# A mixture-of-experts block with four sample stages: one plan of tiles against two, with half of the routing between tiles

**Profiler page.** How to read it: one execution, slowest core, us unless ns; L and a number is a source line. 1 busy time by engine, 2 the same in 40 slices (tenths; PEclk the granted TensorE clock), 3 DMA queues, 4 the chain that set the end, 5 groups by cost and what they waited for, 6 DMA issues and landing times.

```text
span 468.9 us, 8073 instructions
## 1 busy us (share of the span) xinstructions
PE 394.9 (84%) x2458; PEld 347.3 (74%) x2458; DVE 208.7 (45%) x721; ACT 177.7 (38%) x500; POOL 141.4 (30%) x204
## 2 busy tenths in 40 slices
PE   0574353599999999999999999999999999996743
PEld 0534341599999998899899899899799799884432
DVE  3757987011111112263472473373382464367653
ACT  1464421132423324326525525444453363351411
POOL 1795100222322332242243324234233233022110
PEclk9999667599999999999999999999999999998556
DMA  8996124355454465455345354355345434302000
GB/s 299 413 420 216 46 89 173 132 213 203 138 222 165 173 213 176 147 185 193 138 176 174 131 209 174 123 208 187 113 139 204 164 125 156 126 13 90 0 22 22
DMA packets 18328, 76.32 MB, mean 163 GB/s; under 512 B 3566, under 2 KB 5807, under 8 KB 11759
## 3 DMA queue, kind: packets, MB, share of 16 engines
q1 hardware_dynamic: 13678, 62.80, 37.2%
q0 software_dynamic: 4320, 12.33, 7.2%
q10 hardware_dynamic: 288, 0.69, 0.6%
HBM read 66.50 MB, written 9.31 MB: 162 GB/s over the span
## 4 chain that ended last, share of the span: by engine, by line
PE 68%; DVE 15%; DMA 8%; issue 3%; ACT 2%; POOL 2%; SPq 1%; POOLq 0%; DVEq 0%; ACTq 0%
PE ps L806 27%; PE ps L827 25%; DMA late<-returned 6%; PE ps L675 4%; PE ps L846 3%; PE ps L854 3%; PE ps L869 2%; PE ps L877 2%; DVE b_bc L1090 2%; DMA ints<-in_ints 1%; POOL late L419 1%; DVE b_bc L1085 1%; DMA xt<-tokens,row_of 1%; DVE late L1221 1%; PE ps L738 1%
## 5 line engine op out<-in xcount | busy, mean ns | idle before, releaser
L620 ACT ACTIVATE hid_t<-ps,b_col 128x128 f32<-128x128 f32 x312 | 89.0, 368 | 165.2 <-PE ps L806 165.2
L806 PEld LDWEIGHTS ps<-xt_t,w_e 128*128 128x128 f32 x1248 | 146.0, 194 | 5.7 <-issue 2.7
L806 PE MATMUL ps<-xt_t,w_e 128*128 128x128 f32 x1248 | 148.4, 278 | 1.1 <-DVE xt_t L1194 1.1
L827 PE MATMUL ps<-w_sb,hid_t 128*128 x624 | 141.7, 380 | 1.3 <-issue 1.3
L827 PEld LDWEIGHTS ps<-w_sb,hid_t 128*128 128x128 f32 x624 | 115.6, 190 | 16.9 <-issue 2.5
L477 POOL DMA_INDIRECT returned<-y_sb,row_of x39 | 39.0, 1001 | 114.5 <-DVE y_sb L1204 114.5
L472 POOL DMA_INDIRECT xt<-tokens,row_of x39 | 39.3, 1007 | 108.8 <-PE ps L675 107.9
L1194 DVE COPY xt_t<-ps 128x256 f32<-128x256 f32 x39 | 16.6, 425 | 104.6 <-PE ps L675 104.6
L1204 DVE TENSOR_TENSOR y_sb<-ps,b_bc 128x256 f32<-128x256 f32 x39 | 16.5, 424 | 85.6 <-PE ps L827 85.5
L675 PE MATMUL ps<-head,late 128*128 128x128 f32 (+1 forms) x104 | 18.5, 311 | 9.8 <-POOL late L419 4.4
L675 PEld LDWEIGHTS ps<-head,late 128*128 128x128 f32 (+1 forms) x104 | 13.8, 165 | 14.6 <-POOL late L419 4.5
(11 more groups left out here) (210 smaller groups left out, 410.9 us busy)
## 6 DMA issues: line engine op xcount, KB each, us to landing
w_e<-in_w SPq DMA_DIRECT2D x39, 1024.0 KB, 4.9
w_sb<-in_w SPq DMA_DIRECT2D x8, 1024.0 KB, 23.1
late<-returned SPq DMA_DIRECT2D x16, 256.0 KB, 5.8
x_sb<-in_x SPq DMA_DIRECT2D x4, 512.0 KB, 8.2
tokens<-late POOLq DMA_DIRECT2D x4, 512.0 KB, 2.9
out_y<-late SPq DMA_DIRECT2D x16, 128.0 KB
lay<-in_lay SPq DMA_DIRECT2D x1, 1088.0 KB
late<-in_tw SPq DMA_DIRECT2D x1, 1024.0 KB, 8.8
```

Of the source, the lines that this page charges most:

```text
L620: act.activation(hid_t[:, j % 2, c], ps[(HB * j + f) % 3][:, n * P:(n + 1) * P], ACT.Relu, bias=b1_col[:, j % 2, c:c + 1]).then_inc(sm["re ...
L806: ins = pe.matmul(ps[part_no % 3][:, c * P:(c + 1) * P], w1_e[:, j % 2, k, n * P:(n + 1) * P], xt_t[:, j % 2, k], start=k == 0, stop=k == ...
L827: ins = pe.matmul(ps[4][:, 0:D], hid_t[:, j % 2, c], w2_sb[:, ds(e, 1), c, :], start=c == 0, stop=c == FC - 1)
```

**Timings so far.**

| | before |
|---|---|
| median of 3 runs | 466.45 us (465.23 to 467.78) |
| the profiled execution | 470.64 us, span 468.9 us |
| TensorE matmul busy | 394.9 us (84%) |
| VectorE busy | 208.7 us (45%) |
| ScalarE busy | 177.7 us (38%) |
| GpSimd busy | 141.4 us (30%) |
| mean granted TensorE clock | 0.925 |
| the chain that ended last | TensorE 68%, VectorE 15%, DMA 8% |

**Task.**

```python
h = layer_norm(x) * ln_g + ln_b
h = (h - h.mean(1)) * rsqrt(h.var(1) + 1e-8)        # over the tokens of a sample
h = h * gamma(subject) + beta(subject)
probs = softmax(h @ router_w)
gates, idx = top_k(probs, 2); gates /= gates.sum(-1)
hid = relu(h @ exp_w1[e] + exp_b1[e])               # 256 -> 1024, 8 experts
y = sum over the two experts of gate * (hid @ exp_w2[e] + exp_b2[e])
x = x + y
x = layer_norm(up(domain_expert(gelu(down(x)))) + x)
x = rotate(x, theta, phi)
out = silu(scale(t) * sample_norm(x) + shift(t)) @ W_in + b_in
out = silu(scale(t) * sample_norm(out) + shift(t)) @ W_out + b_out
return out + x
```

**Change tried.** The four groups become six units: groups 0 and 1 whole, groups 2 and 3 by samples (`UNITS`). A first plan is made when groups 0 and 1 are routed. It holds only full tiles, at most 128 rows of one expert each, and its first nine (`EARLY`) are run. Units 2 to 5 are turned, styled, routed, ranked and marked in fixed half steps between those tiles (`on`); in half steps 12 to 14 the second plan is made, and tiles 9 to 38 follow it. The tokens of groups 0 and 1 are written twice, to `tokens_early` and `tokens`. The samples open at the half steps in `OPENS`, from 35 on. The root of the variance over time goes from ScalarE (`Sqrt`, and a reciprocal on VectorE) to GpSimd (`pow`). The domain matrices are folded ahead of the first tile. The hidden half tiles use two banks of PSUM in place of three; gathers are issued two tiles ahead in place of three. Some loads change their order, and two are issued at half step 5.

```diff
+EARLY = -(-(2 * GS * TOPK - E * (P - 1)) // P)
+HALF_CELLS = CELLS // 2
+UNITS = ((0, 0, 2), (1, 0, 2), (2, 0, 1), (2, 1, 1), (3, 0, 1), (3, 1, 1))
+LAST = (1, 2, 4, 6)
+TURNED = (0, 0, 2, 5, 2, 2)
...
+OPENS = (35, 41, 47, 53, 59, 65, 71, 79)
+HALVES = OPENS[B - 1] + 18
+def tiles_for(b):
+    return max(EARLY + E, HT * TOPK * (b + 1) + E - 1)
+assert EARLY == 9 and all((OPENS[b] - 1) // 2 >= tiles_for(b) for b in range(B))
...
+        tokens_early = nc.dram_tensor("tokens_early", (NT * P // 2, D), F32, kind="Internal").ap()
...
+            def keep_too(g):
+                sp.wait_ge(sm["back_ready"], LAST[g])
+                sp.dma_start(tokens[GS * g:GS * (g + 1), :].rearrange("(p i) d -> p i d", p=P), h2[:, g]
+                             ).then_inc(kept_too[g], 16)
...
+                if j == EARLY:
+                    sp.wait_ge(sm["plan_ready"], 2)
...
+                on(s, s5=[fetch_late])
...
+            def root_time(q):
+                g, us, _ = unit(q)
+                pool.wait_ge(sm["tstat_done"], q + 1)
+                pool.tensor_tensor(sdt[:, g % 2, 2, :, part_of(us)], sdt[:, g % 2, 1, :, part_of(us)],
+                                   half_u[:, :, part_of(us)], ALU.pow).then_inc(sm["sd_ready"], 1)
+            def keep_tokens(g):
+                pool.wait_ge(sm["back_ready"], LAST[g])
+                rows = (tokens_early if g < 2 else tokens)[GS * g:GS * (g + 1), :]
+                pool.dma_start(rows.rearrange("(p i) d -> p i d", p=P), h2[:, g % 2]).then_inc(kept[g % 2], 16)
...
             def gather_rows(j):
+                if j == EARLY:
+                    pool.wait_ge(sm["plan_ready"], 2)
+                    pool.wait_ge(sm["table_ready"], 2)
+                    for u in range(2):
+                        pool.wait_ge(kept[u], 16 * (NG // 2))
+                        pool.wait_ge(kept_too[u], 16)
                 c = pool.value_load(tile_c[0:1, j:j + 1], min_val=0, max_val=BLOCKS - 1)
                 if j >= 8:
                     pool.wait_ge(stored[j % 2], 16 * (j // 2 - 3))
-                pool.tensor_copy(row_of[:, j % 8], table_u[:, :, ds(c, 1)].rearrange("p w o -> p (w o)")
+                pool.tensor_copy(row_of[:, j % 8], table_u[:, int(j >= EARLY), :, ds(c, 1)].rearrange("p w o -> p (w o)")
                                  ).then_inc(sm["row_ready"], 1)
                 if j >= 2:
                     pool.wait_ge(sm["xtt_done"], j - 1)
                 pool.wait_ge(sm["row_ready"], j + 1)
-                pool.indirect_dma_start(xt[:, j % 2], None, tokens,
+                pool.indirect_dma_start(xt[:, j % 2], None, tokens if j >= EARLY else tokens_early,
                                         bass.IndirectOffsetOnAxis(row_of[:, j % 8, 0:1], 0)).then_inc(load[j % 2], 16)
...
-            for j in range(3):
-                gather_rows(j)
+            pool.wait_ge(sm["tm_mm"], 3)
+            gather_rows(0)
+            gather_rows(1)
+            root_time(2)
+            root_time(3)
             for s in range(HALVES):
                 tile, odd = divmod(s, 2)
-                if odd and tile + 3 < TILES:
-                    gather_rows(tile + 3)
+                if odd and tile + 2 < TILES:
+                    gather_rows(tile + 2)
                 if not odd and 2 <= tile < TILES + 2:
                     scatter_rows(tile - 2)
+                on(s, s3=[lambda: root_time(4)], s5=[lambda: keep_tokens(2)], s4=[lambda: root_time(5)],
+                   s9=[lambda: keep_tokens(3)])
...
-            def time_sd(g):
-                act.wait_ge(sm["tstat_done"], g + 1)
-                act.activation(sdt[:, g % 2, 1].rearrange("p k u -> p (k u)"),
-                               sdt[:, g % 2, 0].rearrange("p k u -> p (k u)"), ACT.Sqrt, bias=tiny[:, 0:1]
-                               ).then_inc(sm["sd_ready"], 1)
...
+                on(s, s0=[lambda: apply_style(2), lambda: apply_style(3)], s1=[lambda: take_turned(4)],
+                   s2=[lambda: take_logits(2), lambda: take_rows(2)], s3=[lambda: take_turned(5)],
+                   s4=[lambda: take_logits(3), lambda: take_rows(3), lambda: apply_style(4)],
+                   s6=[lambda: take_logits(4), lambda: take_rows(4), lambda: apply_style(5)],
+                   s8=[lambda: take_logits(5), lambda: take_rows(5)], s12=[gate])
...
+            def plan_tiles(n, count):
+                pe.wait_ge(sm["plan_step"], n)
+                for r in range(2):
+                    ins = pe.matmul(ps[6][0:1, 64 * r:64 * r + count], of_j[:, r:r + 1], ident[:, 0:count],
+                                    start=True, stop=True)
+                ins.then_inc(sm["plan_mm"], 1)
...
+            route_tokens(0)
+            pe.wait_ge(sm["tw2_loaded"], 16)
+            pe.wait_ge(sm["tm_act"], 1)
+            widen(0, t_w2, 6)
+            pe.wait_ge(sm["wide_done"], 1)
+            narrow(6, 2)
             pe.wait_ge(sm["tm_act"], 2)
-            route_tokens(0)
-            turn_tokens(2)
             rank_tokens(0)
             route_tokens(1)
+            index_tokens(0)
+            rank_tokens(1)
+            pe.wait_ge(sm["tss_loaded"], 16)
+            pe.wait_ge(sm["xnt_ready"], 2)
+            widen(1, t_ss, 0)
+            pe.wait_ge(sm["wide_done"], 2)
+            narrow(0, 3)
+            pe.wait_ge(sm["back_ready"], 2)
+            for b in range(B // 2):
+                fold(b)
+            index_tokens(1)
+            plan_tiles(PLAN_A, EARLY)
+            for b in range(B // 2, B):
+                fold(b)
+            pe.wait_ge(sm["comb_ready"], 1)
+            turn_tokens(2)
+            pe.wait_ge(sm["comb_ready"], 4)
             turn_tokens(3)
...
+                on(s, s0=[lambda: turn_tokens(4)], s1=[lambda: after_ranks(), lambda: route_tokens(2)],
+                   s2=[lambda: turn_tokens(5)], s3=[lambda: route_tokens(3)], s5=[lambda: route_tokens(4)],
+                   s6=[lambda: rank_tokens(2)], s7=[lambda: route_tokens(5)], s9=[lambda: index_tokens(2), lambda: rank_tokens(3)],
+                   s12=[lambda: index_tokens(3)], s13=[lambda: plan_tiles(PLAN_B, TILES - EARLY)])
...
             time_stats(0)
-            dve.wait_ge(sm["sty_act"], 4)
-            dve.tensor_scalar(spl[:, 2], spl[:, 1], 1.0, None, ALU.add).then_inc(sm["sp_step"], 1)
-            variances(2)
             dve.wait_ge(sm["sty_act"], 5)
-            sp_.inc(dve.scalar_tensor_tensor(gam, gam, 0.0, spl[:, 3], ALU.max, ALU.add))
+            sp_.inc(dve.scalar_tensor_tensor(gam, gam, 0.0, spl[:, 2], ALU.max, ALU.add))
             sp_.wait()
             sp_.inc(dve.tensor_scalar(gam, gam, 1e-8, None, ALU.add))
             sp_.wait()
+            coefficients(0)
+            variances(2)
             variances(3)
-            coefficients(0)
             time_stats(1)
-            coefficients(1)
             dve.wait_ge(sm["consts_built"], CONSTS)
             pick(0)
+            coefficients(1)
             queue(0)
-            time_stats(2)
-            coefficients(2)
             mark(0)
             pick(1)
             queue(1)
+            mark(1)
...
+            half_b = B // 2
+            dve.tensor_scalar(full[:, 0, 0], totals[:, half_b - 1], 1.0 / P, -0.498, ALU.mult, ALU.add)
+            r.inc(dve.tensor_scalar(begun[:, 1:half_b + 1], totals[:, 0:half_b], 1.0 / P, 0.498, ALU.mult, ALU.add))
+            r.wait()
+            r.inc(dve.tensor_scalar(full[:, 0, 0], full[:, 0, 0], ROUND, ROUND, ALU.add, ALU.subtract))
+            rounded(begun[:, 1:half_b + 1], begun[:, 1:half_b + 1])
+            r.inc(dve.tensor_tensor(full[:, 1, 1:], begun[:, 1:half_b + 1],
+                                    full[:, 0, 0:1].to_broadcast([P, half_b, E]), ALU.min))
+            r.wait()
+            stop_a = order(full[:, 1], HALF_CELLS, 5, True)
+            assert r.value == PLAN_A - 1, r.value
+            r.inc(dve.nop())
+            take_plan(0, EARLY, 1)
+            table(0, 2)
+            time_stats(2)
...
-            pick(2)
-            queue(2)
-            mark(2)
-            pick(3)
-            dve.sem_inc(sm["gate_exp"], 1)
-            queue(3)
-            mark(3)
...
+            def plan_rest():
+                e = Tally(dve, sm["early_step"])
+                count = full[:, 1, 1:].rearrange("p b e -> p (b e)")
+                e.inc(dve.tensor_tensor(early[:, 0], count, full[:, 1, 0:half_b].rearrange("p b e -> p (b e)"),
+                                        ALU.subtract))
+                e.wait()
+                e.inc(dve.tensor_tensor(early[:, 0], stop_a, early[:, 0], ALU.subtract))
+                e.inc(dve.tensor_scalar(early[:, 1], stop_a, float(EARLY), None, ALU.min))
+                e.wait()
+                e.inc(dve.tensor_scalar(early[:, 0], early[:, 0], float(EARLY), None, ALU.min))
+                e.wait()
+                e.inc(dve.tensor_tensor(early[:, 2], early[:, 1], early[:, 0], ALU.subtract))
+                e.wait()
```

(199 more changed lines are left out.)

353 lines of the change are left out of this document (153 added, 200 removed).

**Effect.** The kernel now needs 2.6% less time.

| | before | after |
|---|---|---|
| median of 10 runs | 467.22 us (465.23 to 468.62) | 455.40 us (451.14 to 458.51) |
| ratio to before | | 0.9735, 95% interval 0.9705 to 0.9766 |
| the profiled execution, its span | 470.64 us, 468.9 us | 455.57 us, 453.8 us |
| TensorE matmul busy | 394.9 us (84%) | 396.2 us (87%) |
| VectorE busy | 208.7 us (45%) | 216.0 us (48%) |

The change made the kernel faster, by 2.65% after the ratio in the table and by 11.8 us between the medians. The ratio leaves out one execution of the changed kernel that was in a slower state, that of 458.51 us.

What follows compares the result with a forecast made beforehand. The prediction took VectorE's chain of waits to bound the kernel up to the first tile and TensorE from there on. From 466.5 us, 23 less ahead of the tiles and 12 back gave 455 us, between 446 and 463.

Steps and rivals of the forecast that it cites:

- Step 1: Ahead of the first tile: groups 2 and 3 leave VectorE's chain, 21.6 us, plus 2 us more; starts about 23 us sooner.
- Step 2: Between tiles: routing of groups 2 and 3 adds 7 us of work on TensorE, plus 3 us of stalls.
- The rival: First sixteen half tiles: each waits 1.5 us for routing, losing 24 us beside 9 added, 476 us; slower given 0.05.
- Step 3: Among the tiles: samples come every three tiles, not four; answers landing later cost 2 us, TensorE's sum unchanged.
- Step 4: Behind the last tile: the last two samples open at the same tiles, so the tail stays.

**Why the prediction was right, and where it was not.**

The prediction was 455 us (446 to 463), faster; 455.4 us were measured, against 467.2 before.

**The main cause.** The kernel is faster because the first tile no longer waits for the routing of groups 2 and 3. The tiles are nearly all of TensorE's work, and up to the first of them it waits mostly for VectorE. Between tiles the same work costs little, as VectorE does its part while TensorE is busy, and TensorE has to do only its own matmuls of it, at full clock: the sixteen of one group took twice 0.93 us there and 3.65 us ahead of the tiles, where the granted clock was 0.55. With nothing changed but that this work was done ahead of the first tile again, the kernel took 476.15 us, 20.8 us more than with it between the tiles, and 2.0% more than before the change (1.3 to 2.8% by the interval). The first tile then began at 90.5 us in place of 64.2, and the tiles took 5.9 us less. In that run VectorE was busy for 9.1 and 8.6 of the last two stretches of 10 us ahead of the tiles, and TensorE for 3.6 and 2.0. The interleaving is therefore worth more than the whole gain, and the rest of the change costs about 8.6 us against before. Of that rest, the longer stretch behind the tiles (4.7 us in the profiled executions) is explained below; what the second plan, the finer units, the root on GpSimd and the second copy of the tokens cost was not measured one by one.

**Step 1, the first tile starts 23 us sooner: right in size, its terms only in part.** It starts 23.5 us sooner (87.7 to 64.2). The prediction made 21.6 us of it from groups 2 and 3 leaving VectorE, and 2 us from smaller things. By the run with that work ahead again, leaving that way is worth 26.3 us in the changed kernel, where that work also brings the finer units and the second plan along. A term was missed: the integers and x of group 1 load earlier. Nearly that order alone, put into the kernel before, made it 0.66% faster (464.25 us), 3.3 us between the medians. As the profiled execution of before was 3 us above its median, the 23.5 us may hold some of that too. And another term came the other way: the first gather of a tile landed in 7.28 us and not in 4.58. While it was under way the DMA engines were busy 1.00 of the time (55.62 to 62.90 us) and moved 333 GB/s; before, they were busy 0.85 (81.72 to 86.30 us) and moved 338 GB/s. So the gather shared them with more traffic, of loads of first weights and copies of tokens; no run took one of them away, so which of them delays it stays open.

**Step 2, 7 us of work and 3 us of stalls between tiles: the work right, the stalls absent.** The starts of the first and the tenth tile are 6.2 us further apart (64.6 before, 70.8 after). By the chain of waits four routings of 0.93 us, the turns of two units (0.9), two index sums of 0.45, rankings and plan add up to 5.9. TensorE waited for none of it, and was busy in all of the 70.8 us: each link stands in a half step behind the one that it needs, so the fixed order did not bite there. The rival, in which each of the first sixteen half tiles waits 1.5 us, did not come to pass.

**Step 3, 2 us more for samples that follow each other more densely: the wrong sign.** From the tenth tile to the end of the last `second` the kernel took 272.6 us before and 270.1 after. TensorE waited 5.3 us there and not 3.4, mostly for answers that came late, but seven foldings of 0.43 us were done ahead of the tiles, and one product of 1.73 us had moved behind them.

**Step 4, the tail (the stretch behind the last tile) stays as long: wrong, and the step that failed.** It grew from 44.0 to 48.7 us. The prediction looked at the two last openings alone, which are the same. The sixth sample opens two half steps later, and its last product falls behind the last tile. There it took 3.77 us and not 1.73, as the granted clock was 1.00 around it before (419 to 425 us) and 0.50 after (408 to 419 us), that is 1.2 of 2.4 GHz; and it holds up the seventh sample: VectorE stood idle for 3.94 us until this product was done, and right behind that wait in its list stood a step of the seventh sample's norm, whose inputs had been ready for about 3 us and which TensorE needs. With that one opening put back to 63, the stretch behind the tiles fell from 48.7 to 43.1 us.

The same run shows that this is no gift to be taken: it took 456.78 us, no less than with the opening at 65. The fifth and sixth samples were then four half steps apart, VectorE had 10 us of work on the two samples before (337.9 to 347.5), and TensorE waited 4.18 us for the sixth; among the tiles 7.1 us were lost, of which 1.7 are the product itself, back among them. With nine tiles from two groups alone the first sample can't open before half step 35, by the condition that the kernel sets for its openings, and from there to 63 five gaps of six do not fit. No run tried the shorter gap elsewhere. The Trainium skill says in "PSUM — Partial Sum Buffer", section "Engine vs sequencer instructions", that the queues of ScalarE, VectorE and GpSimd are strictly first in, first out. The trace agrees: the sums of the sixth sample began at 347.53 us, right behind the last instruction of the work queued before them (347.39 us), and the timeline shows no wait of VectorE from 337.55 us up to them.

**The sum.** By stages -23.5, +6.2, -2.5 and +4.7 make the 15.1 us between the two spans; the medians are 11.8 us apart. The prediction had -23, +10, +2 and 0, together -11. That it came within 0.4 us of the measured time is luck: 3.8 us too much among the first nine tiles and 4.5 behind them stand against 4.7 too little in the tail. With the 0.5 at the head 4.1 us remain, and they don't show because the spans differ by 3.3 us more than the medians do and because the prediction started from 466.5 us and not from 467.2. The mechanism, that the work leaves the way to the first tile and costs about 6 us between tiles, was right.

**What to carry to other kernels.**

Where the engine that bounds the kernel idles while another prepares the whole plan, plan for what is ready and put the rest of the preparation between units of the bound work; price it by the matmuls it adds at full clock, here 6 us against 26, and place each link in a slot behind the one that it needs. In a fixed schedule, check for each item, not for the last one only, whether its last stage still falls before the end of the covering work. Behind that end the same product took 3.77 us here in place of 1.73, and the item that ends last stood behind it in the lists of the engines. The gap between items has a price too: with two of them four half steps apart in place of six, TensorE waited 4.18 us.

**What was not expected of the hardware.**

After the wait of 4.18 us in the run with the opening at 63, the next sixteen matmuls of `second` took 5.21 us in place of 3.46, by the chain of waits of that run:

```profile
350.23 5.21 PE ps L927 x16
...
363.65 3.46 PE ps L927 x16
```

The granted clock of the stretch was 0.67, between stretches at 0.99 and 1.00:

```profile
345.00:350.00 5.00, 0.96 (x6) 0.62 (x6) 4.15 (x12) 1.17 (x5) 1.10 (x1) 0.99 0.63 229
350.00:355.00 5.00, 4.77 (x15) 4.00 (x16) 1.15 (x3) 2.74 (x4) 0.00 (x0) 0.67 0.02 7
355.00:360.00 5.00, 5.00 (x40) 4.24 (x38) 1.67 (x6) 2.68 (x7) 2.95 (x4) 1.00 0.07 26
```

Of the columns the first busy time is TensorE's and the number ahead of the DMA share is the granted clock. The wait thus cost 1.75 us more than its own length. A wait of 1.00 us that ended at 384.83 us in the changed kernel cost little beyond itself: the `second` behind it took 3.72 us in the timeline, and its neighbours 3.62. The Trainium skill, in "TensorE: Matmul & The Clock Gate", section "What's actually happening", says that the throttled state is the default and that activity releases it. The three rows above agree in that the clock came back to 1.00 while TensorE was busy for nearly all of 350 to 360 us; in the stretch that holds most of the wait it still was 0.99, and it was down in the one behind.
